# A token stage with its state input as one-pass products, its first projection ahead of the output, and a new layer's input weights split in two halves

## The chip, the cores and the metric

The kernel runs as one program on one core of a Trainium2 chip (trn2). The metric is the device time in microseconds (us) from the first to the last instruction of the program, and a version is told by the median of its runs. Five engines work side by side, each with a queue in order: PE (TensorE, matrix products into the banks of PSUM; its weight loads are listed as PEld), DVE (VectorE), ACT (ScalarE), POOL (GpSimd) and SP (SyncE), which issues most of the DMAs. They wait for one another through semaphores.

## What is computed

The whole program is a tower of five parts: a token embedding with four state space layers, a selective scan, a mixture of expert slots, a convolution block, and a top-2 mixture of eight experts. The change is in the first part alone, the token stage, on 4 batches of 512 tokens with D = 256, INNER = 512 and N = 64 states:

```python
xp = x @ W_in_l.T
x_in, x_gate = jnp.split(xp, 2, axis=-1)
xc = causal depthwise convolution of x_in with 4 taps, plus cb
u = _silu(xc)
Bu = u @ WB.T
h = DECAY * h + INP * bu          # over the tokens, from h = 0
y = hs @ WC.T + Dv * u
y = (y * _silu(x_gate)) @ Wo.T
z = y + x
x = (z - mean) * rsqrt(var + 1e-05) * g + b
```

This is done for each of four layers, and everything is float32.

## The kernel before, in words

`token_stage` (line 43) holds in SBUF the four batches `h`, a layer's weights and double buffers for what flows between engines. A batch lies transposed, 128 channels on the partitions and 512 tokens along the row, so INNER is four blocks m = 0 to 3, and D two blocks k.

A float32 product of full accuracy is made in one of two ways. Either the operands are float32 and the hardware takes several passes (the state input at line 205: `w_b`, 64 columns, times `u`). Or `split_product` (line 33) takes both operands as a high and a low part of type float32r and makes three one-pass products (high x low, low x high, high x high). Such parts are made by an ACT copy into a float32r tile (the high part) and a subtraction on DVE or POOL (the low part). So it goes for `xT`, `w_in`, `w_c` and `hs`.

The work is a software pipeline written out by hand. `pipeline` (line 90) calls each engine's `step(l, s, n, ...)` for each layer l and batch s, with n = 4 l + s; layer 0 and the three steps of the drain are unrolled, and layers 1 to 3 run in a hardware loop. One step of PE (line 183) issues in this order:

1. eight transposes of batch n (line 194);
2. `output_of_state`, the y products of blocks 2 and 3 of batch n - 2 (line 180);
3. the state input of batch n - 1 (line 205), after `u_ready`;
4. the output of batch n - 2 (line 219), 32 products, after all its gates (`yg_ready`) and after `xT_ready`;
5. the projections of batch n: for each block m six products for the convolution's input (line 229) and six for the gate (line 233). A block may start when the convolution of block m - 2 is done (`p_conv`), as the two banks alternate;
6. the y products of blocks 0 and 1 of batch n - 1.

The other engines' queues in one step:

- ACT (line 245): the high part of `xT` (line 267); in s = 0 the high part of the new layer's `w_in` in one operation of 2048 elements (line 260); in s = 1 `w_c` scaled by INP (line 274) and its high part (line 276); the high part of `hs` (line 250); a copy of an expert weight tile of 2176 elements (`expert_high`, line 290), which has to do with the program's last part only and uses idle engines here; then for each m the first tap (line 297), the gate's SiLU (line 302) and the SiLU of block m - 1 into `u` (line 283).
- DVE (line 335): in s = 0 the taps (line 339, from `par`); the low part of `xT` (line 343); two `yt` (line 330); in s = 0 `w_in_low` (line 323); in s = 1 `d_vec` (line 351); the scan over `hs` (line 356, 64 partitions); LayerNorm's `xg` (line 364) and `h` (line 369), which sets `x_ready`; the low part of `hs` (line 375); in s = 1 `w_c_low` (line 379); two additions for `z` (line 388), statistics (lines 392 and 398); then for each m three convolution steps (line 408), which read the bank and `acc`; two `yt`.
- POOL (line 449): gates `yg` of blocks 2 and 3 (line 447); the variance plus eps and the power -0.5 (lines 454 and 457); `expert_low`, a subtraction of 2176 elements (line 460); gates of blocks 0 and 1.
- SP (line 102) loads each layer's weights and moves the expert tiles in and out, each with a wait for the tile's last reader.

## Time and profile before

| what | value |
|---|---|
| median of 3 runs | 1877.24 us (1875.75 to 1877.88) |
| the profiled execution | 1876.65 us |
| its span, first to last instruction | 1874.8 us |
| PE busy over the span | 1584.8 us (85%) |
| DVE, ACT, POOL busy | 1162.7, 819.8, 699.7 us |
| token stage | 0 to about 475 us |

"Busy" is the time in which the engine had an instruction under way. PEclk or the granted clock is the share of full speed that the throttle gave TensorE, with two levels, 1.2 and 2.4 GHz. A row of a timeline gives the start and the length of one or several instructions of a form in a row, and in brackets how long the engine stood idle before and whose work ended that. The times of a row are microseconds from the span's start.

### The profile page before, as it was taken

How to read it: one execution, taken by the hardware profiler on the slowest of the kernel's cores; microseconds unless marked ns; L12 is line 12 of the kernel's file. 1: busy time of each engine (PE TensorE's matmuls, PEld its weight loads, DVE VectorE, ACT ScalarE, POOL GpSimd, SP SyncE). 2: the span in 40 equal slices, each digit the busy share in tenths (PEclk: the TensorE clock that was granted, in tenths of full speed). 3: DMA queues.
4: the chain of work that ended last, by engine and by line, in shares of the span. 5: the costliest groups of instructions: out<-in, count | busy, mean ns of one | idle time of the engine just before them, and what ended most of it. 6: DMA issues, size and time to landing. Idle time of an engine off the chain costs nothing. (4 is left out here: it accounts for less than half of the span.)

```text
span 1874.8 us, 25598 instructions
## 1 busy us (share of the span) xinstructions
PE 1584.8 (85%) x8326; PEld 1199.7 (64%) x8326; DVE 1162.7 (62%) x2115; ACT 819.8 (44%) x1365; POOL 699.7 (37%) x578
## 2 busy tenths in 40 slices
PE   5999999997568788687777898875999887999997
PEld 3767677775256666575665653264777566888886
DVE  4788788876479998998998450044445433434332
ACT  4444344441379869869876131112322120223231
POOL 6344344434045665755777120000002123333332
PEclk9999999998779889889999798887999998999998
DMA  5433334231100000000000628902920038464221
GB/s 184 172 130 134 153 130 173 109 148 48 36 1 1 1 1 1 2 1 1 2 1 1 220 107 362 421 24 76 307 83 32 29 142 323 132 225 136 38 38 23
DMA packets 58936, 194.41 MB, mean 104 GB/s; under 512 B 9488, under 2 KB 36496, under 8 KB 41648
## 3 DMA queue, kind: packets, MB, share of 16 engines
q1 hardware_dynamic: 49024, 176.30, 25.4%
q0 software_dynamic: 9792, 16.60, 4.2%
q8 instruction: 65, 1.06, 0.2%
q14 instruction: 55, 0.45, 0.1%
HBM read 127.69 MB, written 65.18 MB: 103 GB/s over the span
## 5 line engine op out<-in xcount | busy, mean ns | idle before, releaser
L936 DVE TENSOR_TENSOR_SCAN s_hs<-s_dA,bank 128x512 f32<-128x512 f32 x256 | 301.3, 1203 | 12.8 <-ACT s_dA L795 8.5
L663 PE MATMUL bank<-ident,s_hs 128*128 128x128 f32 x1024 | 170.4, 293 | 48.7 <-DVE s_hs L936 27.8
L652 PE MATMUL bank<-ident,s_w 128*128 128x128 f32 x1024 | 171.1, 294 | 46.3 <-DVE s_hs L936 34.8
L1047 POOL TENSOR_TENSOR s_w<-s_dtxT,s_bc 128x512 f32<-128x512 f32 x128 | 133.0, 1040 | 151.8 <-PE bank L652 147.1
L663 PEld LDWEIGHTS bank<-ident,s_hs 128*128 128x128 f32 x1024 | 129.4, 151 | 82.0 <-DVE s_hs L936 47.1
L795 ACT ACTIVATE s_dA<-s_dt,s_neg_a 128x512 f32<-128x512 f32 x256 | 173.0, 713 | 8.8 <-DVE s_hs L936 8.8
L39 PE MATMUL bank<-s_w,s_xT 128*128 x702 | 171.1, 388 | 2.5 <-DVE s_hh L2356 1.3
L652 PEld LDWEIGHTS bank<-ident,s_w 128*128 128x128 f32 x1024 | 125.9, 150 | 69.2 <-DVE s_hs L936 42.0
L39 PE MATMUL bank<-xT,w_in_high 128*128 128x512 f32 x512 | 165.5, 399 | 2.9 <-DVE xT L343 2.0
L1056 POOL TENSOR_TENSOR s_y<-s_y,s_part 128x512 f32<-128x512 f32 x120 | 154.5, 1288 | 30.6 <-ACT s_part L807 30.2
L408 DVE SCALAR_TENSOR_TENSOR acc<-bank,taps,acc 128x511 f32<-128x511 f32 (+2 forms) x192 | 143.2, 746 | 26.0 <-ACT acc L297 21.5
L39 PEld LDWEIGHTS bank<-s_w,s_xT 128*128 128x128 f32 x702 | 125.6, 190 | 26.1 <-issue 4.8
L219 PE MATMUL bank<-w_out,yg 128*128 128x256 f32 x512 | 120.0, 394 | 19.6 <-POOL yg L447 19.4
L219 PEld LDWEIGHTS bank<-w_out,yg 128*128 128x128 f32 x512 | 99.7, 197 | 47.4 <-issue 21.5
L447 POOL TENSOR_TENSOR yg<-yt,sg 128x512 f32<-128x512 f32 x64 | 87.3, 1386 | 87.7 <-DVE yt L330 60.2
L39 PEld LDWEIGHTS bank<-xT,w_in_high 128*128 128x128 f32 x512 | 97.1, 190 | 25.3 <-DVE xT L343 2.4
L39 PE MATMUL bank<-s_w,s_hT 128*128 (+1 forms) x702 | 101.6, 294 | 1.9 <-DVE s_hT L2372 1.9
L39 PE MATMUL bank<-xT,w_in_low 128*128 128x512 f32 x256 | 100.4, 392 | 0.0
L2406 POOL DMA_INDIRECT out_h<-s_yt,s_xt x39 | 61.9, 1587 | 91.4 <-DVE s_yt L2361 87.8
L2292 ACT ACTIVATE s_hT<-bank 128x512 fp32r<-128x512 f32 x39 | 23.3, 598 | 163.0 <-PE bank L2244 163.0
L814 ACT ACTIVATE s_w<-s_dtxT,s_bc 128x512 f32<-128x512 f32 x128 | 91.5, 717 | 5.8 <-PE bank L652 5.6
L39 PEld LDWEIGHTS bank<-s_w,s_hT 128*128 128x128 f32 (+1 forms) x702 | 89.2, 190 | 7.5 <-issue 2.4
(357 smaller groups left out, 3011.1 us busy)
## 6 DMA issues: line engine op xcount, KB each, us to landing
s_w<-expert_parts SPq DMA_DIRECT2D x16, 2176.0 KB, 11.2
s_W<-in_s_W SPq DMA_DIRECT2D x32, 1024.0 KB, 16.1
expert_rows<-s_pad SPq DMA_DIRECT2D x8, 2193.0 KB, 22.5
expert_low<-in_s_w SPq DMA_DIRECT2D x16, 1088.0 KB, 5.0
expert_parts<-expert_high SPq DMA_DIRECT2D x16, 1088.0 KB, 4.0
expert_parts<-expert_low SPq DMA_DIRECT2D x16, 1088.0 KB, 4.0
s_Wg<-in_s_Wg SPq DMA_DIRECT2D x16, 1024.0 KB, 18.5
w_in<-in_W_inT SPq DMA_DIRECT2D x4, 1024.0 KB, 7.2
```

What stands on the lines that cost most here:

```text
L39: mm = pe.matmul(out, a, b, start=(start and i == 0), stop=(stop and i == len(terms) - 1))
L219: mm = pe.matmul(bank[PT[j]][:, t * D:(t + 1) * D], yg[:, s % 2, k, (2 * j + t) * P:(2 * j + t + 1) * P], w_out[:, k, :], start=(k == 0), ...
L408: dve.scalar_tensor_tensor(acc[:, m % 2, j:T], pb[:, 0:T - j], taps[:, 4 * m + 3 - j:4 * m + 4 - j], acc[:, m % 2, j:T], ALU.mult, ALU.add ...
L447: pool.tensor_tensor(yg[:, s % 2, m, :], yt[:, m % 2, :], sg[:, s % 2, m, :], ALU.mult).then_inc(yg_ready, 1)
L652: mm = pe.transpose(input_bank(g, c)[:, t * P:(t + 1) * P], w[:, g % 2, t, c * P:(c + 1) * P], ident[:, :])
L663: mm = pe.transpose(state_bank(g, t)[:, c * P:(c + 1) * P], hs[:, g % 2, c, t * P:(t + 1) * P], ident[:, :])
L795: act.activation(dA[:, (g * MI + c) % AHEAD, :], dt[:, b % 2, c, :], ACT.Exp, scale=neg_a[:, c, g % S:g % S + 1]).then_inc(dA_ready, 1)
L814: act.activation(w[:, g % 2, t, :], dtxT[:, b % 2, t, :], ACT.Copy, scale=bc[:, b % 2, t, g % S:g % S + 1]).then_inc(w_act, 1)
L936: dve.tensor_tensor_scan(hs[:, g % 2, c, :], dA[:, (g * MI + c) % AHEAD, :], input_bank(g, c)[:, :], 0.0, ALU.mult, ALU.add).then_inc(hs_r ...
L1047: pool.tensor_tensor(w[:, g % 2, t, :], dtxT[:, b % 2, t, :], bc[:, b % 2, t, g % S:g % S + 1].broadcast_to([P, INNER]), ALU.mult).then_in ...
L1056: pool.tensor_tensor(y[:, b % 2, t, :], y[:, b % 2, t, :], part[:, t // 2, :], ALU.add).then_inc(part_added, 1)
L2406: pool.indirect_dma_start(out=out[:, :], out_offset=bass.IndirectOffsetOnAxis(ap=xt[:, i % XR, D:D + 1].bitcast(U32), axis=0), in_=yt[:, i ...
```

## The change

Its parts:

- The state input's operands become parts as well: `w_b_parts` holds 64 columns of `w_b`'s high part and 64 of its low part, `u_parts` the high part of `u` (a second SiLU on ACT) and its low part (a subtraction on POOL). Four products take all 128 columns times the high part of `u`, and four the 64 high columns times its low part. So the bank's rows 0 to 63 and 64 to 127 are summands of one state; the scan, `hs`, `hs_parts` and `w_c` (loaded twice) have 128 rows, and the y products add the two halves up.
- In a step, PE makes the projection of block 0 ahead of the output. DVE convolves block 0 ahead of the additions for `z`.
- The high and low parts of a new layer's `w_in` are made in two halves (block 0 and 1, block 2 and 3), in other places of the queues.
- `w_c` is scaled and copied in one operation, and `w_c_low` scales as well. LayerNorm writes over `z` in place of `xg`. The copy of the taps moves behind the low part of `xT`.
- POOL's subtraction of 2176 elements moves ahead of the variance and waits for `x_ready` of the same step. Its gates of blocks 0 and 1 stand around the last of the new subtractions.

The diff, cut to its core (on PE, `split_product` and `output_of_state` stay as they are):

```diff
-        w_b = sb("w_b", [P, MI, N])
-        w_c, w_c5, w_c_high, w_c_low = sb("w_c", [N, INNER]), sb("w_c5", [N, INNER]), sb("w_c_high", [N, INNER], F32R), sb("w_c_low", [N, INNER], F32R)
+        w_b, w_b_parts = sb("w_b", [P, MI, N]), sb("w_b_parts", [P, MI, 2 * N], F32R)
+        w_c, w_c_high, w_c_low = sb("w_c", [2 * N, INNER]), sb("w_c_high", [2 * N, INNER], F32R), sb("w_c_low", [2 * N, INNER], F32R)
...
+        hs_parts = sb("hs_parts", [2 * N, 2, 2, T], F32R)
+        u_parts = sb("u_parts", [P, 2, MI, T], F32R)
...
-                at(sp, w_in_split, l * 2)
+                at(sp, w_in_low_set, l * 2)
                 sp.dma_start(w_in[:, :, :], a["W_inT"][l]).then_inc(w_in_loaded, 16)
-                at(sp, w_c_scaled, l)
-                sp.dma_start(w_c[:, :], a["W_CT"][l]).then_inc(w_c_loaded, 16)
+                at(sp, w_c_split, l * 2)
+                for i in range(2):
+                    sp.dma_start(w_c[i * N:(i + 1) * N, :], a["W_CT"][l]).then_inc(w_c_loaded, 16)
...
-                at(sp, bu_psum, l * B)
+                at(sp, w_b_split, l * 2)
                 sp.dma_start(w_b[:, :, :], a["W_BT"][l]).then_inc(w_b_loaded, 16)
...
+        half_of = lambda w, i: w[:, :, :].rearrange("p k (g c) -> p (k g) c", g=2)[:, :, i * 2 * P:(i + 1) * 2 * P]
...
-                    at(pe, u_ready, MI * n)
+                    at(pe, u_low, MI * n - 1)
                     at(pe, hs_ready, n - 1)
                     if s == 1:
-                        pe.wait_ge(w_b_loaded, l * 16 + 16)
+                        at(pe, w_b_split, l * 2 + 2)
+                    for k in range(MI - 1):
+                        pe.matmul(bank[PB][:, :], w_b_parts[:, k, :], u_parts[:, 0, k, :], start=(k == 0), stop=False)
                     for k in range(MI):
-                        mm = pe.matmul(bank[PB][0:N, :], w_b[:, k, :], u[:, (s + 1) % 2, k, :], start=(k == 0), stop=(k == MI - 1))
-                    mm.then_inc(bu_psum, 1)
+                        if k == MI - 1:
+                            at(pe, u_low, MI * n)
+                        pe.matmul(bank[PB][0:N, :], w_b_parts[:, k, 0:N], u_parts[:, 1, k, :], start=False, stop=False)
+                    pe.matmul(bank[PB][:, :], w_b_parts[:, MI - 1, :], u_parts[:, 0, MI - 1, :], start=False, stop=True).then_inc(bu_psum, 1)
...
+                def project(m):
+                    at(pe, p_conv, n * MI + m - 1)
+                    for k in range(KD):
...
+                    mm.then_inc(p_psum, 1)
+                    at(pe, g_ready, n * MI + m)
...
+                if new:
+                    at(pe, xT_ready, n + 1)
+                    if s == 0:
+                        at(pe, w_in_low_set, l * 2 + 1)
+                    project(0)
                 if old:
                     at(pe, yg_ready, MI * (n - 1))
-                    if new:
-                        at(pe, xT_ready, n + 1)
-                    else:
+                    if not new:
                         at(pe, z_ready, 2 * n - 4)
...
-                    at(pe, xT_ready, n + 1)
-                    if s == 0:
-                        at(pe, w_in_split, l * 2 + 2)
-                    for m in range(MI):
...
+                    for m in range(1, MI):
+                        if s == 0 and m == 2:
+                            at(pe, w_in_low_set, l * 2 + 2)
+                        project(m)
...
+                def high_w_in(i):
                     act.wait_ge(w_in_loaded, l * 16 + 16)
                     at(act, g_psum, n * MI)
-                    act.activation(w_in_high[:, :, :], w_in[:, :, :], ACT.Copy).then_inc(w_in_split, 1)
...
+                if s == 0:
+                    high_w_in(0)
+                    if isinstance(l, int):
+                        high_w_in(1)
...
+                if s == 0 and not isinstance(l, int):
+                    high_w_in(1)
                 if s == 1:
...
-                    act.activation(w_c5[:, :], w_c[:, :], ACT.Copy, scale=INP).then_inc(w_c_scaled, 1)
-                    at(act, w_c_scaled, l + 1)
-                    act.activation(w_c_high[:, :], w_c5[:, :], ACT.Copy).then_inc(w_c_split, 1)
+                    act.activation(w_c_high[:, :], w_c[:, :], ACT.Copy, scale=INP).then_inc(w_c_split, 1)
...
+                    if m == 0:
+                        at(act, bu_psum, n)
+                    act.activation(u_parts[:, 0, m, :], acc[:, m % 2, :], ACT.Silu).then_inc(u_high, 1)
...
+                if s == 0:
+                    act.wait_ge(w_b_loaded, l * 16 + 16)
+                    at(act, bu_psum, n)
+                    act.activation(w_b_parts[:, :, 0:N], w_b[:, :, :], ACT.Copy).then_inc(w_b_split, 1)
...
+            def low_w_in(l, i):
+                at(dve, w_in_high_set, l * 2 + i + 1)
+                dve.tensor_tensor(half_of(w_in_low, i), half_of(w_in, i), half_of(w_in_high, i), ALU.subtract).then_inc(w_in_low_set, 1)
...
+            def low_w_b(l):
+                at(dve, w_b_split, l * 2 + 1)
+                dve.tensor_tensor(w_b_parts[:, :, N:2 * N], w_b[:, :, :], w_b_parts[:, :, 0:N], ALU.subtract).then_inc(w_b_split, 1)
...
-                    if s == 0:
-                        at(dve, p_conv, n * MI)
-                        dve.tensor_copy(taps[:, :], of_layer(l, slice(0, 5 * MI))).then_inc(taps_set, 1)
+                    if not isinstance(l, int) and s == 0:
+                        low_w_in(l, 0)
...
                     i.then_inc(xT_ready, 1)
+                    if s == 0:
+                        at(dve, p_conv, n * MI)
+                        dve.tensor_copy(taps[:, :], of_layer(l, slice(0, 5 * MI))).then_inc(taps_set, 1)
+                        if isinstance(l, int):
+                            low_w_b(l)
                 if old:
                     gate_input(n - 2, s, (2, 3))
-                if not isinstance(l, int) and new and s == 0:
-                    split_w_in(l)
                 if new and s == 1:
...
+                    dve.tensor_tensor_scan(hs[:, :], decay[:, :], bank[PB][:, :], 0.0, ALU.mult, ALU.add).then_inc(hs_made, 1)
...
+                        i = dve.scalar_tensor_tensor(z[:, (s + 1) % 2, t, :], z[:, (s + 1) % 2, t, :], mv[:, (s + 1) % 2, t, 0:1], ln_g[:, :], ALU.subtract, ALU.mult)
...
+                        i = dve.scalar_tensor_tensor(h[:, (s - 3) % B, t, :], z[:, (s + 1) % 2, t, :], rstd[:, (s + 1) % 2, t:t + 1], ln_b[:, :], ALU.mult, ALU.add)
...
-                    dve.tensor_tensor(w_c_low[:, :], w_c5[:, :], w_c_high[:, :], ALU.subtract).then_inc(w_c_split, 1)
+                    dve.scalar_tensor_tensor(w_c_low[:, :], w_c[:, :], INP, w_c_high[:, :], ALU.mult, ALU.subtract).then_inc(w_c_split, 1)
...
+                def convolve(m):
...
+                if new:
+                    if s == 0:
+                        if not isinstance(l, int):
+                            low_w_in(l, 1)
+                        at(dve, taps_set, l + 1)
+                    convolve(0)
                 if old:
...
-                    if s == 0:
-                        at(dve, taps_set, l + 1)
-                    for m in range(MI):
...
+                    if s == 0 and not isinstance(l, int):
+                        low_w_b(l)
+                    for m in range(1, MI):
+                        convolve(m)
...
+            def low_u(n, s, ms):
+                for m in ms:
...
+                    pool.tensor_tensor(u_parts[:, 1, m, :], u[:, s % 2, m, :], u_parts[:, 0, m, :], ALU.subtract).then_inc(u_low, 1)
...
                 if old:
                     gate(n - 2, s, (2, 3))
+                if mid:
+                    if last:
+                        at(pool, x_ready, n - 2)
+                    at(pool, e_high, n)
+                    pool.tensor_tensor(split[:, (s + 1) % 2, :].bitcast(F32R), split[:, (s + 1) % 2, :], high[:, (s + 1) % 2, :], ALU.subtract).then_inc(e_low, 1)
+                if old:
                     at(pool, var, n - 1)
...
+                if new:
+                    low_u(n, s, (0, 1, 2))
                 if mid:
-                    at(pool, e_high, n)
-                    pool.tensor_tensor(split[:, (s + 1) % 2, :].bitcast(F32R), split[:, (s + 1) % 2, :], high[:, (s + 1) % 2, :], ALU.subtract).then_inc(e_low, 1)
                     at(pool, o_psum, 2 * n - 4)
-                    gate(n - 1, s + 1, (0, 1))
+                    gate(n - 1, s + 1, (0,))
+                if new:
+                    low_u(n, s, (3,))
+                if mid:
+                    gate(n - 1, s + 1, (1,))
```

## Rows read from the trace of the kernel before

**Rows 1.** The stretch of the token stage: busy us of each engine (instructions), granted clock, DMA share, GB/s.
```profile
0.00:475.00 475.00, 423.39 (x1728) 308.65 (x1728) 356.65 (x643) 195.41 (x270) 209.12 (x140) 0.98 0.36 136
```

**Rows 2.** PE in order of time, pass 6, and the output of pass 8: start us, us.
```profile
160.41 0.49 PE L39 MATMUL bank<-hs_parts,w_c_high 64*128 64x512 f32 x1
...
164.60 3.65 PE L205 MATMUL bank<-u,w_b 128*64 128x512 f32 x8
...
168.64 7.14 PE L219 MATMUL bank<-w_out,yg 128*128 128x256 f32 x32 [0.39 <-POOL yg L447]
...
175.43 0.58 PE L39 MATMUL bank<-xT,w_in_high 128*128 128x512 f32 x1
...
176.54 0.39 PE L39 MATMUL bank<-xT,w_in_low 128*128 128x512 f32 x1
...
223.31 8.86 PE L219 MATMUL bank<-w_out,yg 128*128 128x256 f32 x32 [2.71 <-POOL yg L447]
```

**Rows 3.** Three stretches, columns as in rows 1: pass 6, pass 8, pass 8's output.
```profile
160.41:186.60 26.19, 25.80 (x109) 18.93 (x108) 20.89 (x40) 11.31 (x16) 11.15 (x7) 1.00 0.36 139
...
212.76:242.98 30.22, 27.51 (x109) 20.11 (x108) 24.40 (x42) 13.12 (x17) 13.20 (x7) 0.94 0.29 113
...
223.30:231.80 8.50, 8.49 (x32) 7.19 (x33) 4.41 (x10) 2.54 (x2) 0.00 (x0) 0.80 0.32 131
```

**Rows 4.** POOL in order of time: gates and expert split.
```profile
108.29 2.56 POOL L447 TENSOR_TENSOR yg<-yt,sg 128x512 f32<-128x512 f32 x2 [4.69 <-issue]
...
136.91 2.53 POOL L447 TENSOR_TENSOR yg<-yt,sg 128x512 f32<-128x512 f32 x2 [4.48 <-DVE yt L330]
...
163.02 2.54 POOL L447 TENSOR_TENSOR yg<-yt,sg 128x512 f32<-128x512 f32 x2 [4.62 <-DVE yt L330]
...
165.87 2.53 POOL L447 TENSOR_TENSOR yg<-yt,sg 128x512 f32<-128x512 f32 x2 [0.31 <-DVE yt L330]
...
179.70 4.90 POOL L460 TENSOR_TENSOR expert_low<-expert_low,expert_high 128x2176 fp32r<-128x2176 f32 x1
```

**Rows 5.** ACT in order of time, end of pass 5.
```profile
160.52 0.60 ACT L302 ACTIVATE sg<-bank 128x512 f32<-128x512 f32 x1 [0.58 <-PE bank L39]
...
161.01 0.62 ACT L283 ACTIVATE u<-acc 128x512 f32<-128x512 f32 x1
```

**Rows 6.** DVE in order of time, pass 6.
```profile
171.10 1.67 DVE L369 SCALAR_TENSOR_TENSOR h<-xg,rstd,ln_b 128x256 f32<-128x256 f32 x4
...
172.69 0.68 DVE L375 TENSOR_TENSOR hs_parts<-hs,hs_parts 64x512 fp32r<-64x512 f32 x1
...
175.82 0.69 DVE L388 TENSOR_TENSOR z<-bank,h 128x512 f32<-128x512 f32 x1 [1.85 <-PE bank L219]
...
178.29 2.28 DVE L408 SCALAR_TENSOR_TENSOR acc<-bank,taps,acc 128x511 f32<-128x511 f32 x3
```

**Rows 7.** POOL and DVE side by side, from the two engines' timelines, at 523 and 457 us.
```profile
523.92 1.64 POOL L1061 TENSOR_TENSOR s_soft<-s_dt,s_xc 128x512 f32<-128x512 f32 x1 [45.49 <-DVE s_dt L903]
...
523.76 0.69 DVE L903 SCALAR_TENSOR_TENSOR s_dt<-s_pre,s_soft 128x512 f32<-128x512 f32 x1
...
524.36 1.75 DVE L903 SCALAR_TENSOR_TENSOR s_dt<-s_pre,s_soft 128x512 f32<-128x512 f32 x1
...
457.70 1.48 DVE L364 SCALAR_TENSOR_TENSOR xg<-z,mv,ln_g 128x256 f32<-128x256 f32 x1
```

**Rows 8.** Two lines of code: ns min/median/max, first and last start us.
```profile
L323 DVE TENSOR_TENSOR w_in_low<-w_in,w_in_high x4: 2293/2932/2933, 11.9 to 327.8; 128x2048 fp32r<-128x2048 f32 x4
...
L351 DVE COPY d_vec<-par x4: 158/589/595, 39.1 to 357.9; 128x4 f32 x3, 128x4 f32<-128x4 f32 x1
```

**Rows 9.** DVE in order of time, pass 1.
```profile
41.16 1.21 DVE L356 TENSOR_TENSOR_SCAN hs<-decay,bank 64x512 f32<-64x512 f32 x1 [1.86 <-PE bank L205]
```

**Rows 10.** POOL in order of time, last passes.
```profile
432.80 5.04 POOL L447 TENSOR_TENSOR yg<-yt,sg 128x512 f32<-128x512 f32 x4 [4.63 <-DVE yt L330]
...
453.77 5.13 POOL L447 TENSOR_TENSOR yg<-yt,sg 128x512 f32<-128x512 f32 x4
```

More of the change, by code:

```diff
@@ L110, in _ @@
             sp.dma_start(w_b[:, :, :], a["W_BT"][0]).then_inc(w_b_loaded, 16)
-            sp.dma_start(w_c[:, :], a["W_CT"][0]).then_inc(w_c_loaded, 16)
+            for i in range(2):
+                sp.dma_start(w_c[i * N:(i + 1) * N, :], a["W_CT"][0]).then_inc(w_c_loaded, 16)
             sp.dma_start(w_out[:, :, :], a["W_outT"][0]).then_inc(w_out_loaded, 16)
@@ L139, in _ @@
                 load_expert(l - 1, 3, n - 1)
-                at(sp, w_in_split, l * 2)
+                at(sp, w_in_low_set, l * 2)
                 sp.dma_start(w_in[:, :, :], a["W_inT"][l]).then_inc(w_in_loaded, 16)
-                at(sp, w_c_scaled, l)
-                sp.dma_start(w_c[:, :], a["W_CT"][l]).then_inc(w_c_loaded, 16)
+                at(sp, w_c_split, l * 2)
+                for i in range(2):
+                    sp.dma_start(w_c[i * N:(i + 1) * N, :], a["W_CT"][l]).then_inc(w_c_loaded, 16)
                 store_high(l - 1, 3, n - 1)
@@ L255, in step @@
                     return
-                def split_w_in():
+                def high_w_in(i):
                     act.wait_ge(w_in_loaded, l * 16 + 16)
                     at(act, g_psum, n * MI)
-                    act.activation(w_in_high[:, :, :], w_in[:, :, :], ACT.Copy).then_inc(w_in_split, 1)
-                if isinstance(l, int) and s == 0:
-                    split_w_in()
+                    act.activation(half_of(w_in_high, i), half_of(w_in, i), ACT.Copy).then_inc(w_in_high_set, 1)
+                if s == 0:
+                    high_w_in(0)
+                    if isinstance(l, int):
+                        high_w_in(1)
                 at(act, xT_psum, n + 1)
@@ L319, in _ @@
             dve.wait_ge(par_loaded, 16)
-            def split_w_in(l):
-                at(dve, w_in_split, l * 2 + 1)
-                dve.tensor_tensor(w_in_low[:, :, :], w_in[:, :, :], w_in_high[:, :, :], ALU.subtract).then_inc(w_in_split, 1)
+            def low_w_in(l, i):
[4 more added lines that the diff above has]
+                dve.tensor_tensor(w_b_parts[:, :, N:2 * N], w_b[:, :, :], w_b_parts[:, :, 0:N], ALU.subtract).then_inc(w_b_split, 1)
             def gate_input(n, s, ms):
@@ L378, in step @@
                     at(dve, w_c_split, l * 2 + 1)
-                    dve.tensor_tensor(w_c_low[:, :], w_c5[:, :], w_c_high[:, :], ALU.subtract).then_inc(w_c_split, 1)
+                    dve.scalar_tensor_tensor(w_c_low[:, :], w_c[:, :], INP, w_c_high[:, :], ALU.mult, ALU.subtract).then_inc(w_c_split, 1)
+                def convolve(m):
+                    for j, before, done in ((1, p_tap, p_conv1), (2, p_conv1, p_conv2), (3, p_conv2, p_conv)):
+                        at(dve, before, n * MI + m + 1)
+                        dve.scalar_tensor_tensor(acc[:, m % 2, j:T], bank[PP[m % 2]][:, 0:T - j], taps[:, 4 * m + 3 - j:4 * m + 4 - j],
+                                                 acc[:, m % 2, j:T], ALU.mult, ALU.add).then_inc(done, 1)
+                if new:
[4 more added lines that the diff above has]
+                    convolve(0)
                 if old:
@@ L400, in step @@
                 if new:
-                    if s == 0:
-                        at(dve, taps_set, l + 1)
-                    for m in range(MI):
-                        pb = bank[PP[m % 2]]
-                        for j, before, done in ((1, p_tap, p_conv1), (2, p_conv1, p_conv2), (3, p_conv2, p_conv)):
-                            at(dve, before, n * MI + m + 1)
-                            dve.scalar_tensor_tensor(acc[:, m % 2, j:T], pb[:, 0:T - j], taps[:, 4 * m + 3 - j:4 * m + 4 - j],
-                                                     acc[:, m % 2, j:T], ALU.mult, ALU.add).then_inc(done, 1)
+                    if s == 0 and not isinstance(l, int):
+                        low_w_b(l)
+                    for m in range(1, MI):
+                        convolve(m)
                 if mid:
```

40 lines of the change are left out of this document (17 added, 23 removed).

## The prediction

> **What bounds the kernel now.** First the stretches of the span: in the token stage (0 to 475 us) PE is busy 423.4 of 475 us, and nothing the change touches lies behind it [rows 1]. Then PE in order of time through one pass [rows 2]. A pass is one call of the step functions, n = 4 x layer + s; I count from its zero, the first y product on PE, with which pass n - 1 ends (160.41 for pass 6). The state input starts at 4.19, the output at 8.23, the four projections at 15.02, and the next zero is at 26.19 [rows 2, 3]: PE waits for 0.39 us only, for POOL's last gate. A first pass of a new layer (s = 0) takes 30.22 us [rows 3], with 2.71 of waiting for a gate [rows 2]. Last the queues of POOL, ACT and DVE in the same stretch [rows 4 to 6], since the change loads all three: what is spare there decides.
>
> **State input.** Four float32 products, recorded as 8 at one row, last 3.65 us, 4.04 to the output's start [rows 2]. The new form has 8 one-pass products of the kind of which the projections have 48 in 11.17 us (175.43 to 186.60), 0.23 each [rows 2, 3]: 1.9 us, 2.1 less than the 4.04. A switch of operands costs PE up to 0.2; if PE alone counted, a pass would shrink by 1.9 to 24.3 us.
>
> **What it puts on ACT and POOL.** ACT repeats each SiLU: 0.49 us from start to start [rows 5], off the path. POOL gets four subtractions of 512 elements. A gate, the same form, takes 1.26 us (a pair 2.53) [rows 4]. After its zero POOL now runs, in order: low u(2), which may start when ACT's second SiLU of block 2 ends (1.09 + 0.6 = 1.7); gate 0; low u(3); gates 1, 2, 3. Six times 1.26 from 1.8 is 9.35. Gate 3 now runs while DVE begins the four xg operations; one of these slips in between, 0.2 (priced below): 9.55. The output starts 0.24 later (168.40 to 168.64) [rows 2, 4], at 9.8. PE by then has y at 4.3, the state input until 6.2, and the first projection (a quarter of 11.17: 2.8) until 9.0, so it idles 0.8. Then 6.8 of output and 8.4 of three projections: 25.0. A plain pass gains 1.2, not 1.9. There are eight (n = 2, 3, 6, 7, 10, 11, 14, 15): **-9.6**.
>
> **The moved expert split.** POOL's subtraction of 2176 elements (4.91 us) stood behind the variance, at 19.3 of a pass (179.70) [rows 4], over convolutions that read PSUM. Now it waits for x_ready, that is for DVE's last h operation, and starts at about 12.5. On POOL only rstd, which needs the variance at 19 anyway, and low u(0) stand behind that wait. What is queued on DVE right behind is the low half of hs, and behind that, in s = 1 passes, w_c_low, in s = 0 passes the second half of w_in_low; both read two SBUF tensors. The rows on such pairs are in the next stage (lines 1061 and 903, both with two SBUF inputs of 512 elements) [rows 7]: POOL's operation is issued at 523.92 while DVE's s_dt(1) runs (from 523.76, 0.69 us, undisturbed), and s_dt(2), queued behind, takes 1.75 us instead of 0.69: it stood until POOL's operation was over. At 457.70 one xg takes 1.48 instead of 0.4 behind a gate; the xg ahead of it had slipped in between two gates, and the last four gates took 5.13 instead of 4 x 1.26 [rows 10], so 0.1 to 0.2 for such a one. And 512 elements of w_c_low would have exactly the place of s_dt(2): POOL asks 0.08 after h ends, hs_low (0.61) is already running, and POOL has its turn next, for 4.9 us. By the Trainium skill (SBUF — State Buffer, the section on SBUF's two separate sides) the port pair that both engines share is a lock held for the whole instruction, against a DVE operation with two SBUF inputs too; by that rule the trace agrees, with its 1.75 for 0.69.
>
> **s = 1 passes** (n = 5, 9, 13; plain before). DVE: hs_low ends at 13.0 (scan from 6.9 behind the d_vec copy, then xg and h held once by gate 3; lengths of h and hs_low by [rows 6]), w_c_low 4.9 late until 18.5, convolution 0 (2.3) until 20.8, both z additions, statistics and aggregates (0.7, then 2.5 from 175.82 to 178.29 [rows 6], and 0.1 to hand over) until 24.1, convolution 1 until 26.4. PE, done with projection 1 at 19.4, may write bank 2 for block 2 at 20.9 only, and block 3 at 26.4; the pass ends at 29.2 against 26.1: 3.1 each, **+9.3**. Before, w_c_low cost 0.6 and nothing waited.
>
> **s = 0 passes** (n = 4, 8, 12). The first half of w_in_low (1024 elements; between 0.68 for 512 and 2.29 for 2048 [rows 6, 8] that is 1.2) goes ahead of xT and holds POOL by as much: output at 10.8 instead of 10.55. hs_low ends at 14.5, POOL's expert split 19.4, second half 20.6, convolution 0 23.0, z and statistics 26.2, w_b_low 0.5, convolution 1 29.0: end at 31.9. Before: 28.62 (108.29 to 136.91, POOL's first gates [rows 4]), 30.22 [rows 3] and 30.26 (the same gates of pass 12). Sum **+6.6**.
>
> **Start.** In pass 1 the expert split has no x_ready to wait for; it starts at 39.4, when low u(3) of pass 0 is done (convolution until 36.9, two SiLUs, one subtraction). The d_vec copy would be issued at 39.8 and stands until 44.2; in later layers it took 0.59 instead of 0.16 beside gates [rows 8]. The scan, at 41.16 now [rows 9], starts at 44.3, 3.1 later, and with it the row behind it: hs_high, expert copy, tap and gate on ACT, PE's second gate product, which already waits for that now, and the convolutions. The pass ends some 3 later: **+3.0**. The two w_in halves are ready before embedding; nothing.
>
> **End.** With the expert split ahead of the variance, the last four gates end 25.9 after the zero of pass 16 (432.80, its first gate, less 163.02 - 160.41: 430.19) and not at 28.7 (458.90) [rows 10]: **-2.6**.
>
> **Clock.** PE idles 1.5 and 2.8 us in s = 1 passes, 2.6 and 3.2 in s = 0 passes, some 4 at the start. Before, three gaps of 2.7 to 2.8 (one of them in [rows 2]) were followed once by the full clock and twice by an output at 0.80 mean, part of it at 1.2 GHz: 8.5 us for 6.8 ([rows 3], one of the two). Ends of the unknown: nothing, or 7 times 1.7 = 12. Two in three of six long stalls, at 1.4 (some lies in the 0.8 that PE waits anyway): **+5.6**.
>
> **Free of cost**: half w_in_high on ACT (about half of 1.9 us), w_b parts, the second w_c load, LayerNorm written in place, taps copied later: each has the idle time of its engine (ACT is busy 11.3 of 26.2 us, DMA 0.36 [rows 3]); if ACT's were gone, conv 3 would be 0.1 to 0.5 later. Projection 0 ahead of the output only fills PE while POOL gates. y products contract 128 rows instead of 64 and cost the same: the last y products of 64 rows and w_in products of 128 both take 0.39 us (w_in's in [rows 2]).
>
> **Sum.** -9.6 + 9.3 + 6.6 + 3.0 - 2.6 + 5.6 = +12.3. The profiled execution took 1876.65 us (span 1874.8), 0.6 under the median, so 1889.
>
> **Rivals.**
> **A, the forecast, 0.58**: 1889; without any clock loss 1883, with all of it 1895.
> **B, POOL and DVE only slow each other** (0.16, and half measures 0.08): the wait at the pair is shared, not whole. For it: 2048 elements of w_in_low took 2.93 beside two gates and 2.29 alone, 28% more [rows 8]; and a POOL subtraction that is issued late could miss its turn. Against it: the 1.75 and 1.48. Then w_c_low takes 0.9 instead of 5.5, s = 1 passes are plain (-3.6), s = 0 passes end at 27.2 (-7.5), the start is even, no clock lost: -9.6 - 3.6 - 7.5 - 2.6 = -23, 1853. It decides at one point: whether the DVE operation behind hs_low finds POOL at its 2176 elements. If only s = 1 or only s = 0 passes are spared, A loses 12.9 or 14.1 and half the clock's 5.6: 1872 to 1873, and 1867 if plain passes gain the full 1.9 as well.
> **C, the stall is real but PE gets its full 1.9** in plain passes (POOL's operations closer than 1.26), and the clock holds: -15.2 + 9.3 + 6.6 + 3.0 - 2.6 = +1, within the bound. 0.14. POOL's undisturbed pairs all take 2.52 to 2.56 (one in [rows 4]), so it is unlikely in full.
> **D, POOL gets ahead of hs_low too**: every pass from 3 on waits 4.9 us on DVE and lasts about 29: eight times 4 more than in A, 1920 or above. Against it: hs_low starts 0.08 before h ends [rows 6], POOL can't know. 0.04.
> **E**, that the products aren't one-pass or the split isn't moved, is excluded by the text of the code; w_in_low's product is the same kind.
>
> **How the numbers follow.** This kernel's measurement can tell about 0.2%, 3.8 us. Slower: A and D, 0.62. Same: C, 0.14. Faster: B with its halves, 0.24. The range from 1866 to 1900 holds A with both ends of the clock, C and the half measures; it leaves out B and D, 2 in 10. A's own range is 1882 to 1897.
>
> **What would show it.** Right: in s = 1 passes w_c_low at 5 us or more, and PE idle before projections 2 and 3; in s = 0 passes the second w_in_low at 5 to 6 us; a d_vec copy over 4 us near 40 us; plain passes of 25.0 with a wait of 0.8 for yg; state input of 1.8 to 1.9 us; expert_low at 12.5 to 13 of a pass. Wrong: w_c_low under 1 us (then B), hs_low over 1 us (D), plain passes of 24.3 (C), or a PE clock of 1.00 through the stalls (A less 5.6).

## The result, and the profile after

The changed kernel took **1858.82 us** (median of 4 runs, 1856.56 to 1861.39), the kernel before 1877.56 beside it: a ratio of 0.9891, 95% interval 0.9874 to 0.9907. That is faster by 1.1%; I had forecast 1889 and slower. The profiled execution took 1861.39 us, its span is 1859.6. Among the runs further below, one execution of e10 (2340 us) and one of the kernel before beside it (7137 us) were in a slow state and are left out.

The token stage tells the passes best. I measure a pass from the transposes of batch n to those of batch n + 1 on PE, and the stage's end by POOL's last variance (`ve`), at 470.73 us before and 451.99 after: 18.7 us, as much as the medians differ. (The two profiled executions differ by 15.3, as the rest of the program took 3.5 us longer in the second.) Some passes of the kernel after, as stretches of the trace (start, end and length in us, then the busy time of PE, PEld, DVE, ACT and POOL, the granted clock, DMA share, GB/s): n = 3, 4 (s = 0), 5 (s = 1), 6.

```profile
85.68:110.40 24.72, 24.05 (x109) 19.30 (x108) 20.92 (x39) 13.06 (x21) 16.60 (x11) 1.00 0.33 129
110.40:137.42 27.02, 24.43 (x110) 19.22 (x109) 25.39 (x45) 15.28 (x24) 18.74 (x11) 1.00 0.31 118
137.42:162.18 24.76, 24.09 (x109) 19.30 (x108) 21.38 (x41) 13.68 (x22) 17.13 (x11) 1.00 0.34 132
162.18:187.02 24.84, 23.84 (x110) 19.37 (x109) 21.40 (x40) 13.07 (x21) 16.48 (x11) 1.00 0.49 173
```

Plain and s = 1 passes from n = 3 on are the same, 24.7 to 24.8 us (25.97 to 26.24 before; [rows 3] has n = 6), though I had the second at 29.2. The s = 0 passes take 27.0 (28.67, 30.23 and 30.26 before), and I had 31.9. In the kernel before, the second and third of these had a mean granted clock of 0.94, the first 1.00; now all three have 1.00, so some 1.6 us of the gain in each of the two is clock. POOL's busy time in pass 6 rose from 11.15 to 16.48 us. One pass has lost clock: pass 1, at a mean of 0.86, where the kernel before has 1.00.

The place of the error is n = 5 on DVE and POOL, in order of time (`hs_low` is the operation of L404, the low half of hs):

```profile
148.64 0.69 DVE L404 TENSOR_TENSOR hs_parts<-hs,hs_parts 128x512 fp32r<-128x512 f32 x1
149.24 0.69 DVE L408 SCALAR_TENSOR_TENSOR w_c_low<-w_c,w_c_high 128x512 fp32r<-128x512 f32 x1
149.84 0.75 DVE L413 SCALAR_TENSOR_TENSOR acc<-bank,taps,acc 128x511 f32<-128x511 f32 x1
```
```profile
148.88 5.76 POOL L502 TENSOR_TENSOR expert_low<-expert_low,expert_high 128x2176 fp32r<-128x2176 f32 x1 [3.34 <-DVE h L398]
```

The expert split begins at 148.88, while `hs_low` runs, as forecast. But `w_c_low`, the next in DVE's queue at 149.24, takes 0.69 us: it was not held. POOL was, for its operation takes 5.76 us instead of 4.90 [rows 4]. In s = 0 passes likewise: second half of `w_in_low` 1.22 us, expert split 6.29. So the DVE operation of 512 or 1024 elements went ahead of POOL's, all six times.

The start is the other way round. Here the expert split waits for nothing on DVE, and POOL comes to it straight from another operation. On POOL and on DVE, in passes 1 and 2:

```profile
40.06 4.89 POOL L502 TENSOR_TENSOR expert_low<-expert_low,expert_high 128x2176 fp32r<-128x2176 f32 x1
...
68.56 4.80 POOL L502 TENSOR_TENSOR expert_low<-expert_low,expert_high 128x2176 fp32r<-128x2176 f32 x1
```
```profile
40.45 4.52 DVE L380 COPY d_vec<-par 128x4 f32<-128x4 f32 x1
44.89 1.21 DVE L385 TENSOR_TENSOR_SCAN hs<-decay,bank 128x512 f32<-128x512 f32 x1
...
68.76 5.15 DVE L404 TENSOR_TENSOR hs_parts<-hs,hs_parts 128x512 fp32r<-128x512 f32 x1 [0.70 <-ACT hs_parts L264]
```

The copy of four elements and `hs_low` begin 0.39 and 0.20 us behind POOL, and both stand until POOL is done.

PE's waits from 61 to 400 us (total, count, longest) are short and many now; before there was one line, 10.8 us for `yg`, with single waits up to 2.8:

```profile
PE bank L39 <- DVE yt L357: 7.6, 14, 0.7
PE bank L39 <- DVE xT L369: 5.0, 3, 1.7
PE bank L241 <- POOL yg L485: 4.1, 14, 0.4
```

### The profile page after: what moved, and what is told of

It reads as the page before. It is cut to its first block and busy times, and to the rows that moved or that the text cites. A ratio compares the mean times of both kernels' runs of the same rounds, so it can differ in the third digit from the quotient of the medians.

```text
span 1859.6 us, 25861 instructions
## 1 busy us (share of the span) xinstructions
PE 1561.4 (84%) x8326; PEld 1212.0 (65%) x8326; DVE 1175.6 (63%) x2123; ACT 848.0 (46%) x1433; POOL 786.0 (42%) x642
## 5 line engine op out<-in xcount | busy, mean ns | idle before, releaser
L719 PE MATMUL bank<-ident,s_hs 128*128 128x128 f32 x1024 | 171.8, 295 | 46.2 <-DVE s_hs L992 27.2
L39 PE MATMUL bank<-xT,w_in_high 128*128 128x512 f32 x512 | 171.2, 405 | 12.3 <-DVE xT L369 7.0
L241 PE MATMUL bank<-w_out,yg 128*128 128x256 f32 x512 | 118.1, 390 | 11.2 <-POOL yg L485 11.2
L493 POOL TENSOR_TENSOR u_parts<-u,u_parts 128x512 fp32r<-128x512 f32 x64 | 82.5, 1290 | 62.7 <-ACT u_parts L301 62.7
L502 POOL TENSOR_TENSOR expert_low<-expert_low,expert_high 128x2176 fp32r<-128x2176 f32 x16 | 86.5, 5409 | 47.0 <-DVE h L398 47.0
L863 ACT ACTIVATE s_part<-bank,s_bc 128x512 f32<-128x512 f32 x120 | 81.5, 679 | 28.3 <-PE bank L719 16.1
## 6 DMA issues: line engine op xcount, KB each, us to landing
s_w<-expert_parts SPq DMA_DIRECT2D x16, 2176.0 KB, 11.2
s_Wg<-in_s_Wg SPq DMA_DIRECT2D x16, 1024.0 KB, 18.7
```

The lines of the kernel that those rows point to most:

```text
L39: mm = pe.matmul(out, a, b, start=(start and i == 0), stop=(stop and i == len(terms) - 1))
L241: mm = pe.matmul(bank[PT[j]][:, t * D:(t + 1) * D], yg[:, s % 2, k, (2 * j + t) * P:(2 * j + t + 1) * P], w_out[:, k, :], start=(k == 0), ...
L493: pool.tensor_tensor(u_parts[:, 1, m, :], u[:, s % 2, m, :], u_parts[:, 0, m, :], ALU.subtract).then_inc(u_low, 1)
L502: pool.tensor_tensor(split[:, (s + 1) % 2, :].bitcast(F32R), split[:, (s + 1) % 2, :], high[:, (s + 1) % 2, :], ALU.subtract).then_inc(e_l ...
L719: mm = pe.transpose(state_bank(g, t)[:, c * P:(c + 1) * P], hs[:, g % 2, c, t * P:(t + 1) * P], ident[:, :])
L863: act.activation(to, state_bank(g, t)[:, :], ACT.Copy, scale=bc[:, b % 2, t, S + s:S + s + 1]).then_inc(part_ready, 1)
```

## The experiments

All start from the changed kernel. Runs of one group (e1 to e4; e5 to e8; e9 to e12) shared a chip and its runs of the kernel before, so compare ratios across groups. Passes (without n = 1 and 2, where the start still counts) and the stage's end are from each profile.

| kernel | median us | ratio, 95% interval | plain | s = 1 | s = 0 | stage end |
|---|---|---|---|---|---|---|
| before | | 1 | 26.0-26.2 | 26.1 | 28.7-30.3 | 470.73 |
| changed | 1858.82 | 0.9891, 0.9874-0.9907 | 24.7-24.8 | 24.75 | 27.0 | 451.99 |
| e1_gap | 1884.76 | 1.0032, 1.0020-1.0045 | 24.4-24.8 | 30.4-30.5 | 33.2 | 482.64 |
| e2_start_wait | 1854.01 | 0.9870, 0.9853-0.9886 | 24.75 | 24.7 | 27.0 | 444.72 |
| e3_split_late | 1886.37 | 1.0042, 1.0026-1.0059 | 26.0-26.5 | 26.2-27.0 | 27.6-28.2 | 475.72 |
| e4_projection_late | 1917.18 | 1.0226, 1.0204-1.0248 | 27.5-29.2 | 27.5-29.2 | 30.8-31.6 | 501.19 |
| e5_short_gap | 1884.67 | 1.0038, 1.0019-1.0057 | 24.75 | 30.5 | 31.6-33.2 | 482.76 |
| e6_float32_state | 1858.93 | 0.9891, 0.9848-0.9934 | 25.8 | 25.8 | 25.8 | 453.49 |
| e7_whole_w_in | 1868.91 | 0.9951, 0.9933-0.9970 | 24.8 | 24.75 | 29.7-30.0 | 457.76 |
| e8_gate_first | 1865.99 | 0.9933, 0.9914-0.9952 | 25.3 | 25.35 | 27.0-27.9 | 458.41 |
| e9_low_u3_dve | 1855.84 | 0.9867, 0.9841-0.9893 | 24.75 | 24.8 | 27.5-28.2 | 447.94 |
| e10_f32_whole | 1864.19 | 0.9913, 0.9883-0.9942 | 25.8 | 25.8 | 27.5 | 456.75 |
| e11_quarter | 1851.36 | 0.9848, 0.9824-0.9871 | 24.75 | 24.8 | 26.1 | 440.63 |
| e12_both | 1852.78 | 0.9852, 0.9828-0.9876 | 24.75 | 24.7 | 27.5 | 446.45 |

Behind the stage the profiles differ by some us as well (e1's and e5's stages end 12 us later than before, their spans only 7 to 8; e3's 5 and 9): for the steps of this stage its end is the better measure. The profiled execution is one of several: those of e4, e7 and e8 took 1904.87, 1860.41 and 1860.61 us, 12.3, 8.5 and 5.4 under their medians, so their stage's end may show too little of a loss.

### Who has the pair: e1 and e5

The pair is the port pair of the prediction, which DVE and POOL share. Both runs put one short operation on DVE, which reads PSUM alone, between `hs_low` and what follows it.

```diff
                 if new and s == 1:
+                    dve.bn_stats(pause[:, :], bank[PB][:, 0:512])
                     at(dve, w_c_split, l * 2 + 1)
...
                         if not isinstance(l, int):
+                            dve.bn_stats(pause[:, :], bank[PB][:, 0:512])
                             low_w_in(l, 1)
```

e5 has the same two lines with 32 and 128 elements.

> One operation is added on DVE: statistics of the 512 elements of PSUM bank PB into a scratch tile (about 0.6 us, it reads nothing in SBUF), right behind hs_low and ahead of w_c_low (s = 1) and of the second half of w_in_low (s = 0, from layer 1 on). Theory T1, who asks first: POOL's expert split lost the pair in the changed kernel because w_c_low followed hs_low without a gap and POOL's record begins only 0.36 us ahead of it; with 0.6 us between them POOL has the pair, w_c_low lasts 4.5 to 5.2 us, the second half of w_in_low 5.0 to 5.7, the s = 1 passes grow from 24.75 to some 28.5 to 29 us, the s = 0 passes from 27.0 to some 31: 1883 to 1891 us, as my forecast had it. Theory T2, DVE's operations with two SBUF inputs go ahead of POOL's long one whatever the order: w_c_low stays at 0.7, the second half at 1.2, passes grow by 0.6 at most and only if DVE's convolutions are late: 1858 to 1862.

> The same operation between hs_low and what follows it, but short: 32 elements ahead of w_c_low (about 0.1 us), 128 elements ahead of the second half of w_in_low (about 0.2 us). Theory T1a, only the moment counts: POOL asks for the pair about 0.4 us after its record begins (it lost with a lead of 0.36 us in the changed kernel, and won with 0.44 and 0.48 in the rows 7 of the kernel before), so already 0.1 us more tips it: w_c_low 4.9 to 5.3 us, the second half 5.3 to 5.8, passes as with the long gap less 0.5: 1880 to 1887 us. Theory T1b, POOL needs the pair free for some tenths of a us, so a short operation is not enough: w_c_low stays at 0.7, and 1858 to 1862 us; or only the 0.2 us gap is enough: s = 0 passes at 32, s = 1 passes at 24.8: 1875 to 1882 us.

e1, DVE in order of time in its pass 5, and PE's waits in passes 4 and 5:

```profile
152.06 0.69 DVE L405 TENSOR_TENSOR hs_parts<-hs,hs_parts 128x512 fp32r<-128x512 f32 x1
152.67 0.69 DVE L407 BATCH_NORM_STATS2 pause<-bank 128x6 f32<-128x512 f32 x1
153.27 4.70 DVE L409 SCALAR_TENSOR_TENSOR w_c_low<-w_c,w_c_high 128x512 fp32r<-128x512 f32 x1
157.89 2.31 DVE L414 SCALAR_TENSOR_TENSOR acc<-bank,taps,acc 128x511 f32<-128x511 f32 x3
```
```profile
PE bank L39 <- DVE acc L414: 7.9, 4, 2.5
PE bank L39 <- DVE xT L370: 1.7, 1, 1.7
```

e5, DVE and POOL in its pass 5:

```profile
151.91 0.68 DVE L405 TENSOR_TENSOR hs_parts<-hs,hs_parts 128x512 fp32r<-128x512 f32 x1
152.51 0.19 DVE L407 BATCH_NORM_STATS2 pause<-bank 128x6 f32<-128x32 f32 x1
152.62 5.20 DVE L409 SCALAR_TENSOR_TENSOR w_c_low<-w_c,w_c_high 128x512 fp32r<-128x512 f32 x1
```
```profile
152.15 5.11 POOL L504 TENSOR_TENSOR expert_low<-expert_low,expert_high 128x2176 fp32r<-128x2176 f32 x1 [3.34 <-DVE h L399]
```

An operation that uses 0.11 us of DVE's queue and reads no SBUF turns `w_c_low` from 0.69 into 5.20 us, PE waits for the convolutions that the forecast named, and the forecast appears: passes of 30.5 and 31.6 us (one s = 0 pass 33.2), the stage 12.0 us longer than before, the whole slower than before. The totals lie where both expectations had them, though e1's passes are 1.4 to 2.3 us longer than expected there. Theory T2 falls.

What decides here is POOL's lead, from the start of its record to the start of the DVE operation. In the changed kernel 0.36 us lost; 0.47 won in e5 (0.57 ahead of `w_in_low`) and 0.96 in e1. At `s_dt` [rows 7] 0.44 won (523.92 to 524.36). T1b's "some tenths" of a free pair aren't needed. But in e5 the pair is also free for about 0.1 us, so e5 alone doesn't tell the later moment from the short gap. The traces do. `s_dt` has no gap, DVE's two operations overlap by 0.08 us, and with its 0.44 it is held in all 14 traces of this case. With 0.36 neither `w_c_low` nor the second part of `w_in_low` is held in any of 54 rows in ten traces. So the moment alone is enough (T1a), with the edge between 0.36 and 0.44. (The expectation's second lead, 0.48, does not stand in rows 7.)

This edge holds where POOL was idle before. Where its operation follows straight on another of its own it wins with less: 0.20 at 68.56, and in the kernel before 0.24, from the gate at 457.46 to the `xg` at 457.70 that takes 1.48 us [rows 7].

By the Trainium skill (SBUF — State Buffer, the section on who interferes with whom) issue order decides who blocks, and the loser blocks in full. The second half agrees with every row here; for the first, 148.88 against 149.24 is a case where the one recorded first had to wait, so within some 0.4 us the order of the record starts in a trace doesn't tell who blocks.

The clock went with it. The stretches n = 3, 4 and 5 of e1:

```profile
82.97:107.74 24.77, 24.09 (x109) 19.30 (x108) 20.93 (x39) 13.07 (x21) 16.61 (x11) 1.00 0.34 129
107.74:140.98 33.24, 26.30 (x110) 20.26 (x109) 31.01 (x47) 15.63 (x24) 17.50 (x11) 0.95 0.29 111
140.98:171.35 30.37, 26.03 (x110) 20.30 (x109) 26.24 (x43) 14.10 (x23) 16.43 (x11) 0.94 0.35 128
```

PE's same instructions are busy 26.3 and 26.0 us there, for 24.4 and 24.1 without the stalls: 1.9 us a pass, 11 for all six, where the forecast's clock term had 5.6 for these and the start.

### The start: e2

```diff
                 if mid:
+                    if isinstance(n, int) and n <= 2:
+                        at(pool, hs_ready, n)
                     if last:
```

> In passes 1 and 2 POOL's expert split also waits for the low half of hs, where it had no wait on DVE. Theory: the 4.5 us that the d_vec copy stands at 40.45 and the 4.5 us that hs_low stands at 68.8 are this split; without it the copy takes 0.2 to 0.6 us, pass 1 ends about 5 us earlier, pass 2 0.3 to 0.5 us earlier: 1853 to 1854 us, 0.3% under the changed kernel. Rival: the start is set by the loads and the second copy of w_c, or by ACT's doubled SiLU, and the copy only stood beside that: no change, 1858 to 1860.

The copy takes 0.16 us, pass 1 20.0 instead of 25.3 us, pass 2 24.75 instead of 25.2, and the stage ends 7.3 us earlier (1.7 of these ahead of pass 1, where the edit does nothing: profiles differ by as much there). The mean clock of pass 1 is 0.91 instead of 0.86. The theory holds, and with two lines the kernel is at 0.987.

### The order of the parts: e3 and e4

e3 puts POOL's expert split back behind rstd, without its wait for `x_ready`. e4:

```diff
-                    project(0)
                 if old:
...
-                    for m in range(1, MI):
+                    for m in range(MI):
```

and `convolve(0)` moves back likewise.

> POOL's expert split goes back behind rstd, as before the change; all else as changed. Theory: it then fills POOL from 19 to 24 of each pass, where the low halves of u(0) and u(1) now run, and these, low u(2) and the gates come 1 to 2 us later: the output waits for yg by 0.7 to 1.5 us in each pass, 15 passes, and the stage's last gates come some 2.5 us later: 1870 to 1882 us. Pass 1 is as now. Rival: POOL has room for it in either place, and the move is worth the end alone: 1859 to 1863.

> Projection 0 on PE goes back behind the output, convolution 0 on DVE back behind the statistics. Theory: the output starts at 9.2 of a pass, when POOL's gate 3 ends, whatever PE does before; PE idles from 6.2 until then and the pass grows by some 2.6 us, 15 times: 1893 to 1900 us, more than the kernel before. In s = 0 passes PE loses its wait for xT of 1.7 us instead, so they grow by less, 1 us. Rival: the gates come earlier by as much as the projections are late (POOL waits for the last convolution), and each pass grows by under 1 us: 1865 to 1875.

e3, POOL in order of time:

```profile
185.68 4.90 POOL L507 TENSOR_TENSOR expert_low<-expert_low,expert_high 128x2176 fp32r<-128x2176 f32 x1
190.54 3.78 POOL L493 TENSOR_TENSOR u_parts<-u,u_parts 128x512 fp32r<-128x512 f32 x3
194.28 1.29 POOL L485 TENSOR_TENSOR yg<-yt,sg 128x512 f32<-128x512 f32 x1
195.54 1.27 POOL L493 TENSOR_TENSOR u_parts<-u,u_parts 128x512 fp32r<-128x512 f32 x1
196.78 3.81 POOL L485 TENSOR_TENSOR yg<-yt,sg 128x512 f32<-128x512 f32 x3
```

POOL never stops from 185.68 to 200.6, and its first three low halves end 3.1 us after the transposes at 191.18. PE waits for low halves up to 1.8 us. Plain passes are 1.3 to 1.7 longer and s = 1 passes 1.5 to 2.2, for the 0.7 to 1.5 expected, and the stage 23.7; the time, 1886, is above the expected 1870 to 1882. In e4 PE idles 3.12 us ahead of an output (185.24, for `yg`); passes of 27.5 us at full clock are 2.75 longer, as expected, others run at a mean clock of 0.89 to 0.94, which I had not put in, and s = 0 passes grow by 3.8 to 4.5 and not by 1: the kernel is at 1917, above my 1900. So the one-pass state input with either of the two moves undone is **slower than the kernel before**. With the one-pass products in place, both moves are needed.

### What each part is worth: e6, e7, e10

e6 takes the state input's one-pass form back, with what feeds it on ACT, POOL and DVE:

```diff
-                        pe.matmul(bank[PB][:, :], w_b_parts[:, k, :], u_parts[:, 0, k, :], start=(k == 0), stop=False)
...
+                        mm = pe.matmul(bank[PB][0:N, :], w_b[:, k, :], u[:, (s + 1) % 2, k, :], start=(k == 0), stop=(k == MI - 1))
```

e7 makes `w_in_low` in one DVE operation behind `yt(3)`, and `w_in_high` in one ACT copy behind xT; e10 is both.

> The state input goes back to four float32 products on 64 columns; the second SiLU on ACT, the four low halves on POOL and the w_b parts go with it. First projection ahead of the output, two halves and the moved expert split stay. Theory: PE is busy from zero to zero again, 4.0 us of state input for 2.0, and plain passes take 26.0 to 26.3 us, 1.4 more than in the changed kernel; s = 1 the same, s = 0 27.5 to 28.5: 15 times 1.3 is 20, so 1877 to 1881 us: the one-pass products are then nearly all the gain. Rival: much of the gain is from the first projection standing ahead of the output and from the halves (s = 0 passes), and this kernel is at 1864 to 1872 us.

> The input weights of a new layer are split in one operation of ACT and one of DVE, at the places of the kernel before (ACT behind the copies of xT, DVE behind yt(3)); all else as changed. Theory: projection 0 of an s = 0 pass waits for 2048 elements on DVE (2.3 us or more, from 7 to 9.5 of the pass or later beside POOL's gates), the output behind it too, and the scan comes 2.5 us later: s = 0 passes of 29.5 to 31 instead of 27.0, three times: 1867 to 1872 us. Rival: PE's wait for the gates covers it: 1858 to 1863 us.

> The float32 state input of e6_float32_state, and the whole w_in split of e7_whole_w_in: of the change only the first projection ahead of the output and the moved expert split are left (and what goes with w_c). Theory: with 3.6 us of state input PE comes to projection 0 at 7.9 of an s = 0 pass, about when DVE's 2048 elements are done, so the halves were worth little there: s = 0 passes 25.8 to 26.5 us, 1859 to 1862 us. Rival: the halves carry the gain of e6 in the s = 0 passes: 28 us or more, 1866 to 1871 us.

e6, the stretches n = 3, 4 and 5:

```profile
81.20:107.03 25.83, 25.83 (x109) 18.92 (x109) 20.89 (x40) 11.10 (x16) 11.47 (x7) 1.00 0.34 131
107.03:132.82 25.79, 25.79 (x109) 18.92 (x108) 23.99 (x43) 12.88 (x18) 13.76 (x7) 1.00 0.33 125
132.82:158.62 25.80, 25.80 (x110) 18.93 (x109) 22.01 (x42) 11.73 (x17) 12.01 (x7) 1.00 0.31 118
```

This was the surprise. Without the one-pass products the kernel is as fast as with them, as far as the times can tell (0.4% either way): theory and rival had 1877 to 1881 and 1864 to 1872, and it came out at 1858.93. PE is busy all of every pass, the s = 0 ones too, 2.9 to 4.4 us shorter than before, and the start isn't held (pass 1: 20.5 us), since POOL with no low halves to make is done with its split at 38.9. The one-pass form gains 1.0 to 1.1 in each plain and s = 1 pass (0.6 in pass 2; -11.2 in all), and gives back 1.2 in each s = 0 pass (+3.6), 4.8 in pass 1 and 1.3 ahead of it and in the drain; the stage's end moves by 1.5 us. The halves are worth 2.9 us in each s = 0 pass with the one-pass form (e7, as its theory had it) and 1.7 without it (e10), where PE waits 1.71 us for `w_in_low`: there theory and rival both missed, on either side. e6 and e10 keep the change's smaller parts too (`w_c` in one operation, LayerNorm in place, the taps copied later); no run takes them out, nor parts projection 0 from the moved split in the float32 form.

### Waits that only change hands: e8, e9, e11, e12

e8 puts POOL's gate(1) ahead of the low half of u(3). From e2, e9 makes that low half on DVE behind `yt(1)`, e11 splits w_in as one quarter and three, and e12 does both.

```diff
-        half_of = lambda w, i: w[:, :, :].rearrange("p k (g c) -> p (k g) c", g=2)[:, :, i * 2 * P:(i + 1) * 2 * P]
+        half_of = lambda w, i: w[:, :, :].rearrange("p k (g c) -> p (k g) c", g=2)[:, :, i * P:(1 + 3 * i) * P]
...
-                        if s == 0 and m == 2:
+                        if s == 0 and m == 1:
```

> On POOL gate(1) goes ahead of the low half of u(3), which it stood behind; yt(3) on DVE, which needs the buffer that gate(1) frees, may then start 1.2 us earlier, and the scan with it. Theory: the state input waits for the low half of u(3) instead, 0.6 to 1.0 us later than now, and PE then no longer waits for the last gate: pass length within 0.3 of now, 1855 to 1863 us. Rival: the wait of yt(3) is on the path, and passes gain 0.5 or more each: 1850 to 1853 us. Third: the later state input delays the scan by as much and PE too: each pass 0.8 longer, 1870 us.

> From the kernel with the start mended (e2_start_wait), the low half of u(3) moves from POOL to DVE, behind yt(1). PE's waits in a pass of the changed kernel are 0.65 us for yt(1) and 0.2 to 0.4 us for the last gate. Theory: POOL's last gate comes 1.2 us earlier (one operation less, and yt(3) finds its buffer free), PE waits for yt(1) alone, plain passes 24.3 to 24.5 us instead of 24.75: 1847 to 1851 us. Rival: the DVE operation has two SBUF inputs and is held by POOL's gate(0), up to 1.3 us, and xT's low halves, projection 0 and yt(2) behind it are later: 24.8 to 25.3 us, 1854 to 1862 us.

> From e2_start_wait, w_in of a new layer is split as a first quarter (projection 0 alone) and the other three. Theory: of the 1.7 us that PE waits for xT in an s = 0 pass, behind ACT's 1.0 and DVE's 1.2 us for the first half, 0.8 to 1.0 go: s = 0 passes 26.0 to 26.4 us instead of 27.0, three times: 1851.5 to 1853 us, which the times alone can't tell from 1854; the trace does. Rival: the three quarters (1.7 us) delay convolution 0 and the scan's successors, or POOL's split gets in, and s = 0 passes stay at 27.0 or grow to 31: 1854 to 1866 us.

> e9_low_u3_dve and e11_quarter together. If both theories hold their gains add: 1844 to 1849 us, 1.5 to 1.8% under the kernel before. If the low half of u(3) on DVE is held by gate(0), it is the sum of a loss and a small gain: 1852 to 1861 us.

e8, PE's waits from 61 to 400 us:

```profile
PE bank L213 <- POOL u_parts L493: 15.5, 13, 1.9
PE bank L39 <- DVE yt L357: 8.3, 14, 0.7
```

In e8 the wait for the last gate is gone and one of 0.9 to 1.9 for the low half stands in its place: +0.6 a pass, between my first and third case. In e9 the row in question is held once by gate(0):

```profile
158.10 1.43 DVE L456 TENSOR_TENSOR u_parts<-u,u_parts 128x512 fp32r<-128x512 f32 x1
```

and plain passes are unchanged at 24.75, s = 0 passes 0.5 longer, one of them 1.2: neither theory's numbers for plain passes, though the time is the rival's. In e11 PE's wait for xT is gone and a wait of up to 0.6 for a convolution is there instead; s = 0 passes take 26.1, as expected. e12 inherits e9's s = 0 passes. **e11 is the best kernel here**, 1851.36 us, 1.5% under the one before; its interval overlaps e2's, and it is the trace (stage end 4.1 us earlier, 2.6 of it in the s = 0 passes) that sets it apart.

## Why the prediction was wrong

The step that failed is one sentence of "The moved expert split": "POOL asks 0.08 after h ends, hs_low (0.61) is already running, and POOL has its turn next, for 4.9 us". The comparison with `s_dt` [rows 7] was of the right kind, and the mechanism and its price were right where POOL gets its turn (e1, e5). But POOL's record starts 0.16 us after h ends (148.72 to 148.88), not 0.08. `hs_low` starts 0.08 before h ends and the next operation 0.60 behind that, so 0.08 would have made a lead of 0.44, the very one of `s_dt`, and 0.16 makes 0.36. At `s_dt` POOL does start 0.08 after the DVE operation that it waits for; why it takes twice that here, no run shows. I took POOL's being issued while the DVE operation ahead runs for enough, and compared no lead. So the faster kernel is owed in part to luck, to 0.08 us in POOL's start: with a lead of 0.47 (e5) it is slower than the one before.

Rival B named the very point, at 0.16, and gave "a POOL subtraction that is issued late could miss its turn" as one ground. Its name for the mechanism, that the two only slow each other, is not what the runs show: whoever is held is held in full (1.75, 5.15 and 5.20 us for 0.69). Its price, 1853, was 6 us too low: its s = 0 passes of 27.2 were right (27.0), its even start was not (+5.2).

| term | forecast | measured in the stage |
|---|---|---|
| 8 plain passes | -9.6 | -10.4 |
| 3 s = 1 passes | +9.3 | -4.1 |
| 3 s = 0 passes | +6.6 | -8.1 |
| start, through pass 1 | +3.0 | +5.2 |
| end | -2.6 | -1.3 |
| clock | +5.6 | in the rows above |
| sum | +12.3 | -18.7 |

- **s = 1, s = 0 and clock** (but for the start's share) hang on the failed step: together they came out 33.7 us under the forecast, and the other rows 2.7 over it, which makes the 31.0 between the sums. No s = 0 or s = 1 pass loses clock, and two s = 0 passes gain back some 1.6 us each that the kernel before had lost, which the forecast hadn't counted. With POOL given its turn, in e5, the stage's end against before is +12.0, close to the forecast's +12.3, though single terms differ: s = 1 passes +4.4 each for 3.1, their loss of clock included.
- **Plain passes** gained 1.3 us each for the 1.2 forecast (24.75 us long for 25.0), by other waits. PE idles 0.65 us for `yt(1)`, as ACT's two SiLUs a block seem to make the last convolution later (e6, without the second SiLU, has no such wait), and only 0.2 to 0.4 for the last gate where I had 0.8. The forecast missed that `yt(3)` waits for gate(1), whose buffer it takes, up to 1.5 us on DVE; e8 shows that PE has no use for it earlier.
- **Start**: mechanism right (the copy 4.52 us), size short. The scan starts at 44.89, 3.7 us later than before, for 3.1 forecast. Clock comes on top: PE waits 4.88 us for `sg`, and from 49.87 to 54.73 it works at a granted clock of 0.50, some 2.3 us more (an estimate) than its eleven products take at 0.23 each. The forecast had this loss in its clock term. Pass 2 was held as well, which I had not priced: 0.4.
- **End**: right in kind, 1.3 less. The last output but one waits 2.91 us for gates and takes 8.86 us, partly at the low clock, where the kernel before needed 7.17; the last waits 4.19.
- **The state input** takes 2.0 us on PE (165.35 to 167.35), for 1.9 forecast.
- One figure in the s = 0 paragraph is off: an output held by 1.2 us would start at 11.0 by the plain pass's 9.8, and not at "10.8 instead of 10.55". The 31.9 is counted along DVE.
- **Where the gain is from** I had wrong too. Projection 0 ahead of the output "only fills PE while POOL gates", and the halves I put among the costs. By e6 these two and the moved split carry the whole gain, together with the smaller parts; by e3 and e4 the products need the two moves.

## What to carry to other kernels

Where two engines want one port, don't ask which operation is issued first but by how much, and compare that lead with the smallest one that won in the trace in the same situation (the asking engine idle before or not, the port in use or free); if the outcome turns on a tenth of a microsecond, both outcomes belong in the forecast with like chances. A lucky order is also fragile: e5 adds 0.11 us to one queue and loses 1.5%, so a split that must stay behind should wait for what it must not hold, as e2 does at the start. And take the big part out once with the small ones left in: here the reorderings, with the smaller parts, did the work of the part that gives the change its name.

## What the runs showed of the hardware

- POOL, idle before, has the pair at the next boundary of DVE's queue with a lead of 0.44 us or more and not with 0.36 (148.88 to 149.24, and 123.74 to 124.10). Coming straight from another operation of its own, it has it with 0.20 (68.56 to 68.76). I read the first as POOL's asking some 0.4 us after its record starts when it was idle; that is argued from the leads, not measured by itself.
- With the lead of 0.36 it waits for both DVE operations and takes 5.76 or 6.29 us for 4.90, so its record's length shows the wait, as DVE's does.
- A copy of 4 elements per partition took 4.52 us beside the split and 0.16 without it (e2): here its size was no protection.
- An unexplained part: behind the token stage, e1 and e5 take 3.5 and 5.4 us less than the kernel before (span less stage end), the changed kernel 3.5 more. From 1000 to 1200 us their granted clock is 0.93 and 0.94, in the kernels before and after 0.87 and 0.86. Nothing was changed there, and no run tells why.
